# Encoder loop of a vision model: new step lists per engine, the softmax table load moved, a wider transposition, two passes per loop body

## The edit

The step lists of all rounds and engines are new. ScalarE's load of the table set for exponent and logarithm stood behind the last GELU of a group; it now stands in front of the first exponent or logarithm that follows one. The transposition of the maxima takes 128 columns of `nmax` where it took 8, and writes 128 partitions of PSUM instead of 8 (`nmax` is longer for that; only 8 partitions are read later). The loop body holds two passes (`BODIES` = 2), so the loop runs 8 times instead of 16; the DRAM buffers have four more slots of padding. All engines' loops are changed like TensorE's and ScalarE's below.

The core of the diff:

```diff
 ONE_ROW = 4 * HD
-SET_UP = 39
+SET_UP = 33
...
 
-def shift(it, per, k):
-
-    return it * per + k + FIRST
+def shift(at, per, k):
+
+    return at.it * (at.bodies * per) + (at.turn * per + k + FIRST)
 
 
 def start(nc, sems, ahead=()):
...
 SECOND_ROUND = {
...
     "SP": steps("""
-        ~hod-0 ~ksave-1 ~negd-0 ~ud-1 ~embd-0 ~qsave-1 ud-0 ~embd-1 ~stack-1 ~hod-1 ~negd-1 ksave-0 qsave-0 stack-0"""),
+        ~embd-0 ~hod-1 ~hod-0 ~embd-1 ~negd-0 ~ksave-1 ~ud-0 ~qsave-1 ~stack-1 ~negd-1 ksave-0 ~ud-1 qsave-0 stack-0"""),
...
 THIRD_ROUND = {
...
     "SP": steps("""
-        ~ksave-1 ~negd-0 ~hod-0 ~embd-1 ~hod-1 ~ud-1 ~qsave-1 ~stack-1 ksave-0 ~negd-1 ~embd-0 qsave-0 stack-0
-        ksave-1 qsave-1"""),
+        ~embd-1 ~negd-0 ~qsave-1 ~ksave-1 ~stack-1 ksave-0 ~negd-1 ~hod-1 ~ud-1 ~embd-0 ~hod-0 ~ud-0 qsave-0 qsave-1
+        stack-0 ksave-1 negd-0"""),
 }
 
 ROUND = {
     "PE": steps("""
-        ~b-1-7 ~fc1b-0 ~neg-0 ~b-1-1 ~b-1-4 ~fc2-0 ~v-1 c-0-2 c-0-3 ~proj-1 c-0-1 var1-0 ~b-1-6 c-0-0 ~var2-1 ~b-1-2
-        w-0-1 ~b-1-3 w-0-0 ~fc1a-1 ~b-1-0 ~fc1b-1 k-0 ~b-1-5 c-0-7 ~fc2-1 ~neg-1 c-0-4 c-0-5 q-0 c-0-6 w-0-2 b-0-4
-        c-1-0 w-0-3 c-1-3 v-0 c-1-2 c-1-1 var1-1 b-0-6 w-1-1 b-0-2 w-1-0 c-1-6 proj-0 c-1-7 b-0-1 q-1 c-1-4 var2-0
-        b-0-0 c-1-5 k-1 b-0-5 w-1-3 b-0-3 fc1a-0 b-0-7 w-1-2"""),
+        ~b-1-4 ~fc2-0 c-0-2 ~v-1 c-0-1 c-0-3 ~proj-1 var1-0 c-0-0 ~b-1-2 ~var2-1 ~b-1-3 w-0-0 w-0-1 ~b-1-5 ~b-1-0
+        ~fc1a-1 ~fc1b-1 ~b-1-6 k-0 ~fc2-1 c-0-7 c-0-5 ~neg-1 v-0 c-0-4 q-0 c-0-6 w-0-2 b-0-4 c-1-0 w-0-3 c-1-3
+        var1-1 c-1-2 b-0-6 b-0-2 w-1-1 c-1-1 c-1-7 proj-0 c-1-6 q-1 b-0-1 b-0-0 w-1-0 c-1-4 var2-0 b-0-5 k-1 c-1-5
+        b-0-7 fc1b-0 b-0-3 w-1-2 b-1-7 w-1-3 neg-0 fc1a-0 b-1-1"""),
     "ACT": steps("""
-        ~geb-0 ~nmt-0 ~lnd-1 ~rd-1 sq1-0 exp-0-2 exp-0-3 exp-0-1 ~sq2-1 ln1-0 exp-0-0 ~ln2-1 ~rs2-1 rs1-0 ~gea-1
-        ~geb-1 khi-0 exp-0-7 ~nmt-1 exp-0-4 exp-0-5 qhi-0 exp-0-6 sq1-1 oa-0 exp-1-0 exp-1-3 exp-1-2 exp-1-1 lnd-0
-        rd-0 ln1-1 rs1-1 exp-1-6 exp-1-7 sq2-0 qhi-1 exp-1-4 ln2-0 rs2-0 exp-1-5 khi-1 gea-0 oa-1"""),
+        ~rd-1 exp-0-2 sq1-0 exp-0-1 exp-0-3 ~sq2-1 exp-0-0 ln1-0 ~ln2-1 ~rs2-1 rs1-0 ~gea-1 ~geb-1 khi-0 exp-0-7
+        ~nmt-1 exp-0-5 exp-0-4 qhi-0 exp-0-6 oa-0 sq1-1 exp-1-0 exp-1-3 exp-1-2 lnd-0 ln1-1 rd-0 rs1-1 exp-1-1
+        exp-1-7 exp-1-6 sq2-0 qhi-1 exp-1-4 ln2-0 rs2-0 khi-1 exp-1-5 geb-0 oa-1 nmt-0 gea-0 lnd-1"""),
     "DVE": steps("""
-        ~red-0-3 ~red-0-7 ~red-1-7 ~ob-1 ~red-1-1 ~swap-1 ~fadd-0 ~red-1-4 ~on-1 ~vcp-1 ~padd-1 ~red-1-6 ~red-1-2
-        ~y2-1 ~red-1-3 y1-0 ~red-1-0 ~red-1-5 klo-0 ~fadd-1 red-0-4 qlo-0 ob-0 vcp-0 swap-0 red-0-6 on-0 red-0-2
-        y1-1 padd-0 red-0-1 qlo-1 red-0-0 y2-0 red-0-5 klo-1"""),
+        ~red-1-4 ~fadd-0 ~on-1 ~vcp-1 ~padd-1 ~red-1-2 ~red-1-3 ~y2-1 ~red-1-5 y1-0 ~red-1-0 ~red-1-6 klo-0 ~fadd-1
+        vcp-0 qlo-0 red-0-4 ob-0 swap-0 red-0-6 red-0-2 on-0 y1-1 padd-0 red-0-1 red-0-0 qlo-1 red-0-5 y2-0 klo-1
+        red-0-7 red-0-3 red-1-7 ob-1 swap-1 red-1-1"""),
     "POOL": steps("""
         eo-0 eo-1"""),
     "SP": steps("""
-        ~negd-0 ~stack-1 ksave-0 ~negd-1 qsave-0 stack-0 ksave-1 qsave-1"""),
+        ~stack-1 ksave-0 ~negd-1 qsave-0 qsave-1 stack-0 negd-0 ksave-1"""),
 }
 
...
+        u_dram = nc.dram_tensor("u_dram", (TOK, B + 8 * IMG, P), F32).ap()
+        ho_dram = nc.dram_tensor("ho_dram", (PAIRS + 8, P, N), F32).ap()
 
         qk_dram = nc.dram_tensor("qk_dram", (2, 2, 2, P, N), F16).ap()
...
             keo = two("keo", [P, IMG, 2, TOK], F16)
-            nmax = two("nmax", [P, IMG, 2, HEADS], F16)
+            nmax = two("nmax", [P, 3 * IMG * 2 * HEADS + P // 2], F16)
             idh_s = ssb("idh_s", [P, P], F16)
...
                     "u_out": u_out, "cls": cls_done}
             ITERS = PAIRS // 4
+            BODIES = 2 if ITERS % 2 == 0 else 1
...
 
-                def __init__(self, it, last=False):
-                    self.it, self.banks = it, last_part if last else body
+                def __init__(self, it, turn=0, last=False):
+                    self.it, self.turn, self.bodies = it, turn, BODIES
+                    self.banks = last_part if last else body
                     self.counts = last_counts if last else body_counts
                     self.units, self.slots = units[last], slots[last]
 
...
 
                 s = sems[name][step[1]] if name in BY_PAIR else sems[name]
-                eng.wait_ge(s, shift(at.it, body_counts[name][1], count(at, name, r, step)))
+                eng.wait_ge(s, shift(at, body_counts[name][1], count(at, name, r, step)))
 
             def wait_all(eng, at, name, r, wanted):
...
                             wait(sp, at, "ho", r, ("ho", p))
                             sp.sem_inc(ho_seen, 1)
-                            sp.dma_start(ho_slots[bass.ds(at.it, 1), 2 * r + p].rearrange("a p n -> (a p) n"),
+                            sp.dma_start(ho_slots[bass.ds(at.it, 1), 4 * at.turn + 2 * r + p].rearrange("a p n -> (a p) n"),
                                          ho[p][:, :]).then_inc(ho_out[p], 16)
                         elif step == "ud":
...
+                        play(At(it, turn), BODY["SP"])
                 early = (GRP // IMG - 1) // 4 + 3 <= ITERS
                 if not early:
-                    play(At(ITERS, last=True), LAST["SP"])
+                    play(At(ITERS // BODIES, last=True), LAST["SP"])
                 for p in range(2):
-                    sp.wait_ge(u_out[p], shift((GRP // IMG - 1) // 4 + 3 if early else ITERS, 64, 0 if early else 64))
+                    sp.wait_ge(u_out[p], FIRST + 64 * ((GRP // IMG - 1) // 4 + 3 if early else ITERS + 1))
                 sp.dma_start(uin_first[:, :, :], u_dram[0:P, 4 * IMG:GRP + 4 * IMG, :]).then_inc(uin_ready, 16)
                 if early:
...
                                 for t, (t0, tn) in enumerate(TILES):
                                     c0 = b * TOK + t0
-                                    last = pe.matmul(ps[0:HEADS, c0:c0 + tn], nmax[p][0:tn, b, t, :], idh_s[0:tn, 0:tn],
+                                    h0 = HEADS * (2 * b + t)
+                                    last = pe.matmul(ps[:, c0:c0 + tn], nmax[p][0:tn, h0:h0 + P], idh_s[0:tn, 0:tn],
                                                      start=True, stop=True)
                             fulls(last, at, r, "neg", p)
                         elif step == "fc2":
                             product(at, r, "fc2", p, [fc2_s[:, l2, j, :] for j in range(2)],
                                     [gl[p][:, j, :] for j in range(2)], ("fc1a", "fc1b"))
...
-                play(At(ITERS, last=True), LAST["PE"])
+                with pe.Fori(0, ITERS // BODIES) as it:
+                    for turn in range(BODIES):
+                        play(At(it, turn), BODY["PE"])
+                play(At(ITERS // BODIES, last=True), LAST["PE"])
 
             @blk.scalar
...
@@ -964,19 +967,20 @@
                     result(act, at, r, step, p)
                     act.activation(into[p][:, :], into[p][:, :], ACT.Exp, scale=-0.5).then_inc(rstd_done, 1)
 
-                def next_table(steps, i):
-
-                    for k in range(1, len(steps) + 1):
-                        step = steps[(i + k) % len(steps)][1][0]
-                        if step in ("gea", "geb"):
+                def table_left(steps, i):
+
+                    for r, x in (BODY["ACT"] + steps[:i])[::-1]:
+                        if x[0] in ("gea", "geb"):
                             return "gelu"
-                        if step in NORM_STEPS:
+                        if x[0] in NORM_STEPS:
                             return "norm"
 
                 def play(at, steps):
                     for i, (r, x) in enumerate(steps):
                         step, p = x[0], x[1]
                         s, l1, l2 = r % 2, layer(r, 0), layer(r, 1)
+                        if step in NORM_STEPS and table_left(steps, i) == "gelu":
+                            act.preload_act_table_set(NORM_SET)
                         if step == "exp":
                             n = x[2]
                             tn = TILES[n % 2][1]
@@ -1049,12 +1053,11 @@
                             ps = ready(act, at, r, d, p)
                             evacs(act.activation(gl[p][:, j, :], ps[:, 0:N], ACT.Gelu, bias=bias_s[:, l2, 3 + j:4 + j]),
                                   at, r, d, p)
-                            if next_table(steps, i) == "norm":
-                                act.preload_act_table_set(NORM_SET)
-
-                with act.Fori(0, ITERS) as it:
-                    play(At(it), BODY["ACT"])
-                play(At(ITERS, last=True), LAST["ACT"])
+
+                with act.Fori(0, ITERS // BODIES) as it:
+                    for turn in range(BODIES):
+                        play(At(it, turn), BODY["ACT"])
+                play(At(ITERS // BODIES, last=True), LAST["ACT"])
 
 
 
...
```

(100 more changed lines are left out.)

19 lines of the change are left out of this document (9 added, 10 removed).

## What the kernel has to compute

```python
for i in range(DEPTH):                                   # DEPTH 4, HEADS 8, DIM 128
    y = layernorm(h, ln1_w[i], ln1_b[i])
    q, k, v = split(y @ qkv_w[i] + qkv_b[i])
    attn = softmax(einsum('bhnd,bhmd->bhnm', q, k) * scale)
    o = einsum('bhnm,bhmd->bhnd', attn, v)
    h = h + (o @ proj_w[i] + proj_b[i])
    y = layernorm(h, ln2_w[i], ln2_b[i])
    y = gelu(y @ fc1_w[i] + fc1_b[i])
    h = h + (y @ fc2_w[i] + fc2_b[i])
h = layernorm(h, norm_w, norm_b)
```

## Baseline

| quantity | value |
|---|---|
| time, median of three runs | 6340.61 us (6319.35 to 6342.98) |
| profiled execution: its own time / span | 6308.26 us / 6306.4 us |
| TensorE busy | 5607.0 us (89% of the span) |
| ScalarE busy | 4771.4 us (76%) |
| VectorE busy | 4241.6 us (67%) |
| mean granted TensorE clock | 0.956 of full speed |
| scores, one unit of four matmuls (L849) | 255 ns a matmul, 8256 of them |
| table loads (L1050 and L1053) | 275 and 260, 1283 ns each |

### One profiled run, no edit

One profiled execution on the slowest core, in us unless ns is written; L12 is line 12 of the kernel. 1 busy time (PEld: TensorE's weight loads), 2 busy tenths in 40 slices (PEclk: granted clock), 3 DMA queues, 4 the chain that ended last, 5 costly groups with the idle time before them and its releaser, 6 DMA issues. The chain is left out here.

```text
span 6306.4 us, 133555 instructions
## 1 busy us (share of the span) xinstructions
PE 5607.0 (89%) x42444; PEld 3168.8 (50%) x42444; DVE 4241.6 (67%) x8477; ACT 4771.4 (76%) x8082; POOL 836.2 (13%) x929
## 2 busy tenths in 40 slices
PE   5999999899999999999989899999999999978687
...
ACT  3787878787878778787878787878788787845554
...
GB/s 60 94 62 96 66 88 68 87 73 71 89 74 79 69 90 66 94 64 90 70 91 68 76 79 75 87 75 81 69 92 64 94 64 96 77 107 109 81 222 180
...
## 3 DMA queue, kind: packets, MB, share of 16 engines
...
## 5 line engine op out<-in xcount | busy, mean ns | idle before, releaser
L1117 DVE TENSOR_REDUCE nmax<-psA 69x4 f16<-69x788 f32 (+1 forms) x2058 | 1984.9, 972 | 772.8 <-PE psA L836 723.9
L989 ACT ACTIVATE prob<-psA 69x788 f32<-69x788 f32 (+1 forms) x2064 | 1651.4, 820 | 406.3 <-PE psA L849 302.4
L849 PE MATMUL psA<-qst,kst 65*128 65x197 f16 (+1 forms) x8256 | 1035.5, 255 | 218.9 <-DMA qst<-nmT 96.3
L1074 POOL TENSOR_TENSOR keo<-ksp,half_s 128x394 f16<-128x394 f16 x512 | 421.6, 846 | 4999.6 <-ACT ksp L1025 4999.6
L849 PEld LDWEIGHTS psA<-qst,kst 65*128 65x128 f16 (+1 forms) x8256 | 693.9, 107 | 738.4 <-issue 389.0
L868 PE MATMUL psO<-prob,vals 128*32 128x197 f32 (+1 forms) x16512 | 923.6, 342 | 13.0 <-ACT prob L989 1.9
L836 PE MATMUL psA<-keo,qsp 32*128 32x394 f16 (+1 forms) x4112 | 680.3, 346 | 95.9 <-issue 45.0
L836 PEld LDWEIGHTS psA<-keo,qsp 32*128 32x128 f16 (+1 forms) x4112 | 204.0, 98 | 924.5 <-issue 610.0
L868 PEld LDWEIGHTS psO<-prob,vals 128*32 128x32 f32 (+1 forms) x16512 | 438.6, 111 | 318.6 <-issue 170.5
L878 PE MATMUL psD<-sq,mean_s 128*128 128x394 f32 x1302 | 578.5, 527 | 11.0 <-ACT sq L955 10.9
L960 ACT ACTIVATE rstd<-psD,eps_s 128x394 f32<-128x394 f32 x651 | 380.2, 584 | 172.9 <-PE psD L878 171.8
...
## 6 DMA issues: line engine op xcount, KB each, us to landing
...
```

Of the source, the lines that this page charges most:

```text
L849: last = pe.matmul(psA[0:tn, m, j // 2, (j % 2) * TOK:(j % 2 + 1) * TOK], kst[s][p][0:ONE_ROW + 1, 4 * g + j, b * TOK + t0:b * TOK + t0 + tn],
L989: act.activation(prob[0:tn, n % 4, :, :].rearrange("p (a c) n -> p a c n", c=2), psA[0:tn, slot_of(at, r, ("c", p, n)), :, 0:2 * TOK].rear ...
L1074: last = pool.tensor_tensor(keo[p][:, :, e, :], ksp[p][:, 0, :].rearrange("p (b t) -> p b t", b=IMG), half_s[:, e:e + 1].unsqueeze(2).to_b ...
L1117: dve.tensor_reduce(nmax[p][0:tn, b, t, 4 * g:4 * g + 4].rearrange("p (a c) -> p a c", c=2), psA[0:tn, slot_of(at, r, ("b", p, n)), :, 0:2 ...
```

## A guess before measuring

TensorE was taken to set the encoder loop's time: (60 + 40 + 30) x 1.37 = 178 us of waits, plus 40 for jumps, minus 20, about 200 us saved. Forecast 6140 us, range 6030 to 6260.

## Timing with the edit

Change in run time: -8.3%.

The changed kernel takes 5818.86 us, median of four runs (5810.13 to 5820.93), against 6341.8 us beside it (6319.35 to 6361.4): a ratio of 0.9174, 95% interval 0.9142 to 0.9206. That is 523 us less, where 200 were forecast and the range ended at 6030.

The account below looks back on a forecast made before the run.

Parts of the forecast that it names:

- the four waits it named: TensorE's longest waits in a 4000 us window: negated maxima row 71.5 us, key residue 47.7, keys 33.3, patches 25.6.
- The load in front of the copy of the negated maxima: ScalarE, before scores: copying ahead of the 1.28 us table load frees the row 1.3 us earlier, saving 60 of 71.5 us.
- The key residue: Transposition of the second pair: one more score unit ahead of it saves 40 of 47.7 us waited, 0.6 us each time.
- Waits for the stacked keys and the image patches: Patch load issued first in its round: frees the patches and relieves the keys, saving 30 of 59 us in the window.
- The clock: 1.1 us at each jump: Loop jump: granted clock falls to 0.81 over six microseconds, costing about 1.1 us besides the jump's 3.8 us.
- The order of products costs nothing in itself: TensorE in the encoder loop: no term given; the prediction said what counts is which of its waits go.
- Half the jumps, 40 us: End of the loop body: two passes per body save 8 of 16 jumps, 40 us.
- 128 columns instead of 8: 0 us: Transposition of the maxima: transposing all columns moves as many rows as before, so 0 us.
- 20 us lost to the second linear product: Second linear product: waits for a GELU after the copy, about 0.2 us in some hundred rounds, 20 us lost.
- The other side: Reordered lists: the four waits reappear at other steps; 0.3 us more in each of 128 rounds, ending near 6345 us.

## Looking back

### Why the forecast had the direction and missed the size

The kernel became 523 us faster (6341.8 to 5818.86 us); the forecast said 200 us. The main cause is the new step lists: with the old lists and everything else of the change the kernel took 6129.51 us, so the lists carry 311 us by the two times, or 330 by each one's ratio to the kernel before beside it. The table load comes second: moving it alone, in the old kernel, gave 163 us. The double body and the wider transposition are each 25 us or less.

The step that failed is the one that turned waits into time. The forecast added up idle time of TensorE, and put the time in which TensorE is busy at nothing but 9 us of lost clock at the jumps. For the same matmuls, 4000 us of the loop before became 3645 us: 152 us less idle and 203 us less busy. Over the loop, 1.37 times that stretch, this is about 208 us of idle and 279 us of busy time; the two profiled runs lie 490 us apart. So the idle time came out close to the forecast's 188 us (its sum without the lost clock), and the busy time, which it left out, was the larger part: about 140 us of it is the clock, and about 140 us matmuls that follow each other more closely at full clock. (Ends of matmuls are modelled in the profile, so the line between idle and busy is not sharp.) That the idle sum was close is partly luck, since two of its errors cancel: in a stretch of 4000 us the four waits it named gave up 164 us, where 130 were counted, and the waits for ScalarE grew from 41 to 112 us.

- *The load in front of the copy of the negated maxima costs about 0.9 us a round.* Right in mechanism and size. With the load moved alone the wait for the copied row fell from 71.5 to 13.4 us in a 4000 us stretch of the loop. The Trainium skill, "ScalarE: Activation LUTs", section "Table sets: the hidden batching unit", says that cheap functions such as copy and identity are in every set; the trace agrees, since after the change the copy runs under the GELU's table and the load follows it.
- *The key residue (what the half-precision keys leave) is waited for because too little work stands ahead of the transposition; the new list puts a score unit there.* Right size, wrong cause. The 47.7 us wait is gone with the load moved and the old list kept: the same load stood between the GELU and the first half of the keys, from which the residue is made. One cause was booked as two, one of them to the lists. The load moved takes 1.2 us off a plain round (one of the five of each pass of eight that play the common list: 36.4 to 35.2) and about 11 us off a whole pass in the profiled runs, so some 180 us in 16 passes, a little over the 163 of the medians.
- *Waits for the stacked keys and the image patches: 30 of 59 us, by issuing the patch load first.* Mis-sized, and half the cause was missed. Both waits went (the keys from 33.3 to 4.2 us, the patches from 25.6 to none). The patch load explains only its own wait: with the loads late again the kernel took 5864.03 us, 45 us more (1.0% by the ratios), and the keys were still on time. The keys came late because their stack stood in the in-order DMA list behind a store that waited 16 us for a later result; that stack put ahead of the store alone, in the old kernel, gave 91 us.
- *The clock: 1.1 us at each jump.* One of the two large misses. The forecast looked at the clock at the jump only. The other waits of the first rounds are followed by half clock too (0.51 in six microseconds behind the wait for keys), and over the span half clock fell from 555 to 274 us. Runs of the kernel before put a price on it: 6346 us at a granted 0.952 and 6289 us at 0.960, so 7.1 us for each 0.001, and 0.956 to 0.976 is worth about 140 us. The Trainium skill, "TensorE: Matmul & The Clock Gate", section "HAM oscillation — how this bites in real kernels", describes this: DMA waits in a loop throttle the array again and again, at a cost of half the throttled time. By that rule the 281 us are worth 140 us, an estimate that agrees with the runs.
- *The order of products costs nothing in itself.* This term was left out of the sum, and is the other large miss. A plain round at full clock took 35.2 us with the old lists and the load moved, and 34.2 us with the new lists. TensorE's idle time in it was nearly the same (1.5 and 1.4 us), so most of this microsecond is the same matmuls packed closer: units of one kind follow each other more often (two weighted sums in 1.48 us where each takes 0.81 us apart). Counted in the traces, the 284 matmuls of a plain round change their kind (tiles or shape) 79 times with the old lists and 72 times with the new, so the round gains about 0.13 us for each change saved, which is also what the two weighted sums save. If every round gains as much, that is about 120 us in 128 rounds, a good part of what the lists carry. That the neighbours cause it was read from the traces and not tried alone.
- *Half the jumps, 40 us.* Mis-sized: with one pass per body the kernel took 5830.75 us, 12 us more by the two times and 25 by the ratios, not clear of the noise; the jump's 2.9 us of wait, eight times, would be 23 us. The Trainium skill, "Runtime: NRT & Kernel Launch", section "Instruction fetch mechanics", says that a taken branch to code outside the window in hand must fetch it first; the trace shows a wait at each jump that the profile puts down to nothing else, and no run here shows the fetch itself.
- *128 columns instead of 8: 0 us.* Held within the measurement: 5826.78 us with 8 columns, and a plain round of 34.24 us against 34.22.
- *20 us lost to the second linear product.* That wait came, larger than counted: 0.5 us a time instead of 0.2, 38.3 us in 4000 and so about 47 us over the shorter loop; it was outweighed.
- *The other side, waits that reappear at the next step,* was real in kind: with the load moved alone the wait for VectorE to read the maxima out grew from 5.7 to 44.6 us. The new lists took that back to 16.3 us, but products wait longer for ScalarE to read a softmax tile (64.6 us where it was 20.3).

These parts overlap (idle time, clock and packing are one view of the same 523 us; the load, the lists, the jumps and the transposition are another), so they do not add across the two views. Of what the lists carry, the place of the key stack and of the patch loads were tried alone; the rest, more than half, was not taken apart by runs.
